# Message stage of a graph network: one read per three pairs, sums one group later, indices loaded by fours, bucket positions as two bf16 parts

**Profile.** How to read it: one execution, slowest core, us unless ns; L and a number is a source line. 1 busy time by engine, 2 the same in 40 slices (tenths; PEclk the granted TensorE clock), 3 DMA queues, 4 the chain that set the end, 5 groups by cost and what they waited for, 6 DMA issues and landing times. The chain is left out here.

```text
span 5428.5 us, 118933 instructions
## 1 busy us (share of the span) xinstructions
PE 3745.2 (69%) x23756; PEld 2779.1 (51%) x23757; DVE 3453.1 (64%) x10166; ACT 2635.8 (49%) x6674; POOL 3379.9 (62%) x3384
## 2 busy tenths in 40 slices
PE   1366676777777777777665457777777777777774
PEld 1254454666665666666555434444444444444442
DVE  3665556778777777777655665555555555555555
ACT  0111111334333333443564257677777777777774
POOL 2037777677777777777300077777777777777771
PEclk8587878999999999999998755555555555555555
DMA  3565534786687767776555533333333333333334
GB/s 108 124 144 131 116 89 124 182 190 163 161 191 186 170 160 159 160 159 157 148 155 137 128 82 76 76 80 74 74 79 74 74 78 74 77 74 74 79 73 108
DMA packets 585091, 646.65 MB, mean 119 GB/s; under 512 B 109233, under 2 KB 518642, under 8 KB 584632
## 3 DMA queue, kind: packets, MB, share of 16 engines
q1 hardware_dynamic: 413279, 396.10, 31.3%
q0 software_dynamic: 107328, 215.37, 15.5%
q10 hardware_dynamic: 64153, 32.28, 2.4%
HBM read 459.60 MB, written 196.53 MB: 121 GB/s over the span
## 5 line engine op out<-in xcount | busy, mean ns | idle before, releaser
L1154 POOL DMA_INDIRECT message_rows<-m_rows,m_place x1664 | 1727.3, 1038 | 597.9 <-issue 509.7
L1561 POOL DMA_INDIRECT g_rows<-h_rows,g_place x1664 | 1610.8, 968 | 586.6 <-issue 424.1
L1730 PE MATMUL g_ps<-g_rows,g_member 128*128 128x129 f32 x3328 | 1204.8, 494 | 446.4 <-DVE acc L1662 240.9
L1730 PEld LDWEIGHTS g_ps<-g_rows,g_member 128*128 128x128 f32 x3328 | 830.8, 311 | 744.5 <-issue 360.1
L1085 PE MATMUL m_ps_sum<-m_back,m_match 128*128 128x128 f32 x4992 | 685.8, 288 | 463.9 <-ACT m_match L1126 458.4
L1115 ACT COPY m_rows<-m_ps_rows 128x512 f32<-128x512 f32 x416 | 243.6, 585 | 1539.4 <-PE m_ps_rows L1068 956.9
L1085 PEld LDWEIGHTS m_ps_sum<-m_back,m_match 128*128 128x128 f32 x4992 | 607.8, 196 | 528.4 <-issue 377.6
L1800 ACT ACTIVATE g_member<-g_away,g_weight,g_minus 128x128 f32<-128x128 f32 x1664 | 820.1, 493 | 61.0 <-PE g_ps L1730 0.4
L1662 DVE SCALAR_TENSOR_TENSOR acc<-acc,g_shrink,g_ps 128x129 f32 x1664 | 577.6, 347 | 395.9 <-DVE acc L1662 208.8
L1795 ACT ACTIVATE g_away<-iota,dst_cols 128x128 f32<-128x128 f32 x1664 | 644.9, 388 | 0.0
L1010 DVE TENSOR_TENSOR sum_rows<-sum_rows,m_ps_sum 128x128 f32 x1248 | 358.7, 287 | 352.8 <-PE m_ps_sum L1085 206.0
(11 more groups left out here) (275 smaller groups left out, 4796.7 us busy)
## 6 DMA issues: line engine op xcount, KB each, us to landing
m_back<-message_rows SPq DMA_DIRECT2D x1248, 129.0 KB
m_wide<-item_dst SPq DMA_DIRECT2D x416, 128.0 KB
g_wide<-item_dst SPq DMA_DIRECT2D x104, 512.0 KB
message_rows<-zero SPq DMA_DIRECT2D x392, 129.0 KB, 4.8
m_high<-item_high SPq DMA_DIRECT2D x416, 87.0 KB
message_rows<-m_rows,m_place POOLq DMA_INDIRECT x1664
g_rows<-h_rows,g_place POOLq DMA_INDIRECT x1664
pre_rows<-sum_rows ACTq DMA_DIRECT2D x14, 448.0 KB, 6.5
```

The source lines that it names most:

```text
L1154: pool.indirect_dma_start(k.table_d[:], bass.IndirectOffsetOnAxis(place[:, r, t:t + 1], 0), rows[:, r, t, :], None, bounds_check=SPOTS - 1 ...
L1561: pool.indirect_dma_start(rows[:, r, j, 1:D + 2], None, k.h1_d[:], bass.IndirectOffsetOnAxis(place[:, r, j:j + 1], 0)).then_inc(row_in[r], 16)
L1730: pe.matmul(ps[:, j % BANKS, 0:D + 1], member[:, j % SLOTS], rows[:, r, j, 0:D + 1], start=True, stop=True).then_inc(summed, 1)
```

**Old kernel.**

| | us |
|---|---|
| time, median of 3 runs | 5391.46 (5389.07 to 5396.03) |
| the profiled execution's own time | 5430.26 |
| its span | 5428.5 |
| TensorE busy | 3745.2 (69%) |
| VectorE busy | 3453.1 (64%) |
| GpSimd busy | 3379.9 (62%) |
| ScalarE busy | 2635.8 (49%) |

**Computes.**

```python
def _L0_gnn_ref(x, edge_index, Wn_w, Wn_b, Wg_w, Wg_b, Wa_w, Wa_b):
    row, col = (edge_index[0], edge_index[1])
    x_col = x[col]
    alpha = jax.nn.sigmoid(x_col @ Wa_w + Wa_b)
    neigh = x_col * alpha
    aggr = jax.ops.segment_sum(neigh, row, num_segments=x.shape[0])
    return jnp.tanh(x @ Wn_w + Wn_b + (aggr @ Wg_w + Wg_b))
...
edge_index = jnp.stack([src, dst])           # edges are sorted by dst
h = jnp.maximum(_layernorm(x, axis=-1), 0.0)
x = x + _L0_gnn_ref(h, edge_index, ...)
h = jnp.maximum(_layernorm(x, axis=-1), 0.0)
x = x + _L1_gnn_ref(h, ..., src, dst, edge_type_460)   # attention over dst
```

**Change tried.** In the message stage:
- one DMA reads the three pairs of a group (they lie next to each other) instead of three; the table gets three spare pairs at its end, and two pairs behind each part's last bucket are cleared before the stage, since a read of three may run past it;
- `sum_up` runs one group later on TensorE, and `add` two groups behind `choose` on VectorE;
- `wide` and `high` get four buffers instead of two, and are fetched four groups ahead; register loads for places and tiles are made once per four groups;
- bucket positions, counted from the middle of a part, are kept as a bf16 part `high_part` (a rounded copy, made by ScalarE) and the rest `low_part`; TensorE adds them into its sums with bf16 identity matmuls in `count` and `before` in place of one f32 matmul in `before`; `src_tile` is bf16.

```diff
 # clears, before the stage (SyncE)
+            for end in load_numbers(nc, mybir.EngineType.SP, k.end_at[:], SPOTS - 2 * ALIGN):
+                sp.dma_start(k.table_d[bass.ds(end, 2 * ALIGN), :].rearrange("(q p j) d -> p q (j d)", p=P, j=2),
+                             bc(k.zero[:].unsqueeze(1), [P, 2, 2 * WIDE])).then_inc(ended, 16)
+            sp.wait_ge(ended, 16 * PARTS)
...
 # SyncE
             def bring(i, r):
-                g, s = RING * i + r, r % 2
-                wait(sp, members, g - 1)
-                wait(sp, picks, g - 1)
-                sp.dma_start(wide[:, s], group(dsts, g).partition_broadcast(P)).then_inc(wide_in[s], 16)
...
-            def fetch(i, r):
-                h = RING * i + r
-                at = load_numbers(nc, mybir.EngineType.SP, row_of[:, pairs(h)], SPOTS)
-                wait(sp, totals, PG * (h - RING + 1))
-                for q in range(PG):
-                    sp.dma_start(back[:, r, q], k.table_d[bass.ds(at[q], ALIGN), :].rearrange("(p j) d -> p (j d)", j=2)
-                                 ).then_inc(back_in[r], 16)
+                g = RING * i + r
+                wait(sp, members, g - RING + 1)
+                wait(sp, picks, g - RING + 1)
+                sp.dma_start(wide[:, r], group(dsts, g).partition_broadcast(P)).then_inc(wide_in[r], 16)
...
+            def places_of(i):
+                return load_numbers(nc, mybir.EngineType.SP, row_of[:, bass.ds(i * RING, RING), 0], SPOTS)
+
+            def fetch(i, r, at):
+                wait(sp, totals, PG * (RING * (i - 1) + r + 1))
+                sp.dma_start(back[:, r], k.table_d[bass.ds(at[r], PG * ALIGN), :].rearrange("(q p j) d -> p q (j d)", p=P, j=2)
+                             ).then_inc(back_in[r], 16)
...
 # VectorE
             def move_on(g, s, n):
-                dve.wait_ge(counted, g + 1)
+                dve.wait_ge(headed, g + 1)
                 wait(dve, ranked, g)
-                dve.tensor_tensor(k.base[:, 1 - s], k.base[:, s], ps_count[:, 0:TILES], ALU.add).then_inc(based, 1)
+                dve.tensor_tensor(low_part[:, 1 - s], ps_count[:, 0:TILES], high_part[:, 1 - s], ALU.subtract).then_inc(based, 1)
...
+            def homes(h, n):
+                return load_numbers(nc, mybir.EngineType.DVE, tile_of[:, bass.ds(h * PG, n * PG)], TILES - 1)
+
-            def add(h, s):
-                tiles = load_numbers(nc, mybir.EngineType.DVE, tile_of[:, pairs(h)], TILES - 1)
+            def add(h, s, tiles):
                 dve.wait_ge(totals, PG * (h + 1))
...
             with dve.Fori(LATE, SUMS) as i:
+                tiles = homes(RING * i - 2, RING)
                 for r in range(RING):
                     choose(i, r)
-                    add(RING * i + r - 1, (r - 1) % 2)
+                    add(RING * i + r - 2, r % 2, tiles[PG * r:])
...
 # TensorE
             def count(g, s, n):
                 pe.wait_ge(hots, 2 * g + 1)
-                pe.wait_ge(based, g + n + 1)
+                pe.wait_ge(based, g + 2 * n + 2)
+                pe.matmul(ps_count[:, 0:TILES], k.identb[:], high_part[:, s], start=True, stop=False)
+                pe.matmul(ps_count[:, 0:TILES], k.identb[:], low_part[:, s], start=False, stop=False)
...
             def before(g, s):
                 rank = both[:, s, :, 0:TILES]
-                pe.matmul(rank, k.ident[:], bc(k.base[:, s].unsqueeze(1), [P, W, TILES]), start=True, stop=False)
+                pe.matmul(rank, k.identb[:], bc(high_part[:, s].unsqueeze(1), [P, W, TILES]), start=True, stop=False)
+                pe.matmul(rank, k.identb[:], bc(low_part[:, s].unsqueeze(1), [P, W, TILES]), start=False, stop=False)
...
-                    if sums:
-                        sum_up(i - LAG, r)
+                    h = RING * (i - LAG) + r
+                    if sums and not (isinstance(h, int) and h == 0):
+                        sum_up(h - 1, (r - 1) % RING)
...
 # ScalarE
+            def head(g, s):
+                act.wait_ge(counted, g + 1)
+                wait(act, ranked, g)
+                act.copy(high_part[:, 1 - s], ps_count[:, 0:TILES]).then_inc(headed, 1)
+
             def step(i, sums):
                 for r in range(RING):
+                    head(RING * i + r, r % 2)
                     send(i, r)
```

More of the change, by code:

```diff
@@ L44 @@
 FILLS = 7
+HALF = PAIRS * ALIGN // 2
+assert HALF < 2 ** 16
 PB = -(-PAIRS // P)
@@ L476, in _ @@
             act.wait_ge(k.zeroed, 1)
-            act.dma_start(k.table_d[SPOTS:SPOTS + ALIGN, :].rearrange("(p j) d -> p (j d)", j=2),
-                          k.zero[:]).then_inc(k.emptied, 16)
+            act.dma_start(k.table_d[SPOTS:SPOTS + PG * ALIGN, :].rearrange("(q p j) d -> p q (j d)", p=P, j=2),
+                          bc(k.zero[:].unsqueeze(1), [P, PG, 2 * WIDE])).then_inc(k.emptied, 16)
             act.dma_start(k.x_d[NODES:NODES_P, :], k.zero[0:NODES_P - NODES, 0:D]).then_inc(k.x_copied, 16)
@@ L587, in _ @@
             link_up(dve.tensor_tensor(need[:], upto[:], need[:], ALU.subtract))
+            link_up(dve.tensor_scalar(k.begin[:], need[:], float(ALIGN), float(HALF), ALU.mult, ALU.subtract))
             for n in range(PARTS):
-                link_up(dve.tensor_scalar(k.begin[:, n], need[:, n], float(ALIGN), float(n * PAIRS * ALIGN), ALU.mult, ALU.add))
-            link_up(dve.tensor_tensor(k.fill_at[:].rearrange("a (r t) -> a r t", r=PARTS), k.begin[0:1], total[0:1, :, 0:TILES], ALU.add))
+                link_up(dve.scalar_tensor_tensor(k.fill_at[:, n * TILES:(n + 1) * TILES], k.begin[0:1, n], float(n * PAIRS * ALIGN + HALF),
+                                                 total[0:1, n, 0:TILES], ALU.add, ALU.add))
             for n in range(PARTS):
@@ L595, in _ @@
                 link_up(dve.tensor_scalar(place[:, n], pair_no[:], float(n * PAIRS), float(ALIGN), ALU.add, ALU.mult))
+            for n in range(PARTS):
+                link_up(dve.tensor_scalar(k.end_at[:, n:n + 1], upto[0:1, n, TILES - 1:TILES], float(n * PAIRS), float(ALIGN), ALU.add, ALU.mult))
             link_up(dve.tensor_scalar(pair_rows[:, 0], found_tile[:], float(TILES - 1), None, ALU.min))
@@ L647, in stage_nodes0 @@
         psM = c.ps("n_psM", [P, 8, 2, D])
-        filled = c.sem("n_filled")
+        filled, ended = c.sem("n_filled"), c.sem("n_ended")
         held, noted, wts, zeroed, tail_in, bias_in, biased = (
@@ L849, in stage_messages0 @@
         RING = 4
-        wide = c.sb("m_wide", [P, 2, W * P], BF16)
+        wide = c.sb("m_wide", [P, RING, W * P], BF16)
         member = c.sb("m_member", [P, 2, W, P])
@@ L857, in stage_messages0 @@
         rows = c.sb("m_rows", [P, RING, W, WIDE])
-        high = c.sb("m_high", [STACK, 2, W * P], BF16)
+        high = c.sb("m_high", [STACK, RING, W * P], BF16)
         pick = c.sb("m_pick", [STACK, 2, W * P], BF16)
@@ L868, in stage_messages0 @@
         chunks = back[:].rearrange("p r q (j d) -> p r (q j) d", j=2)
-        wide_in = [c.sem("m_wide_in0"), c.sem("m_wide_in1")]
+        wide_in = [c.sem(f"m_wide_in{r}") for r in range(RING)]
         members, hots, picks, ranked, read, spots, places, types, masked, summed, rowed, counted = (
@@ L872, in stage_messages0 @@
                                       "summed", "rowed", "counted"))
-        based = c.sem("m_based")
+        high_part = c.sb("m_high_part", [P, 2, TILES], BF16)
+        low_part = c.sb("m_low_part", [P, 2, TILES], BF16)
+        based, headed = c.sem("m_based"), c.sem("m_headed")
         landed = [c.sem(f"m_landed{r}") for r in range(RING)]
@@ L897, in stage_messages0 @@
         tile_of = k.pair_row[0:1, 0].rearrange("a r p -> a (r p)")
-        row_of = k.pair_row[0:1, 1].rearrange("a r p -> a (r p)")
+        row_of = k.pair_row[0:1, 1].rearrange("a r (g q) -> a (r g) q", q=PG)
         @block.sync
@@ L902, in bring @@
             def bring(i, r):
-                g, s = RING * i + r, r % 2
-                wait(sp, members, g - 1)
-                wait(sp, picks, g - 1)
-                sp.dma_start(wide[:, s], group(dsts, g).partition_broadcast(P)).then_inc(wide_in[s], 16)
-                sp.dma_start(high[:, s], group(highs, g).partition_broadcast(STACK)).then_inc(wide_in[s], 16)
-            def fetch(i, r):
-                h = RING * i + r
-                at = load_numbers(nc, mybir.EngineType.SP, row_of[:, pairs(h)], SPOTS)
-                wait(sp, totals, PG * (h - RING + 1))
-                for q in range(PG):
-                    sp.dma_start(back[:, r, q], k.table_d[bass.ds(at[q], ALIGN), :].rearrange("(p j) d -> p (j d)", j=2)
-                                 ).then_inc(back_in[r], 16)
+                g = RING * i + r
+                wait(sp, members, g - RING + 1)
+                wait(sp, picks, g - RING + 1)
+                sp.dma_start(wide[:, r], group(dsts, g).partition_broadcast(P)).then_inc(wide_in[r], 16)
+                sp.dma_start(high[:, r], group(highs, g).partition_broadcast(STACK)).then_inc(wide_in[r], 16)
+            def places_of(i):
```

(78 more changed lines are left out.)

**Outcome.** Change in run time: +2.4%.

The changed kernel takes 5519.27 us (median of 4 runs, 5518.75 to 5522.07) against 5392.98 us for the kernel before: ratio 1.0236, 95% interval 1.0218 to 1.0253. That is 126 us slower.

A forecast was written before the change was run, and what follows sets the result against it. The prediction took GpSimd's indirect scatters to set the message stage's pace; 60 us from waits for positions plus 35 us from the tail minus 2 us gave 93 us, so 5298 us, between 5235 and 5350.

The forecast's parts named there:

- That scatters on GpSimd set the pace, and that only their waits for positions, 60 of some 79 us, could be won: Message stage: GpSimd's 1,664 scatters set the pace; only the 78.9 us wait for positions from VectorE is winnable, 60 us taken.
- That VectorE's loads for four groups at once would cut the 0.62 us ahead of each group's adds to about 0.3 in the closing loop, 35 us: Tail after the last scatter, 108 groups: later sums and registers loaded for four groups cut 0.62 us to about 0.3, 35 us.
- That batching the loads bears only on the closing loop: Message stage: register loads for four groups at once were counted only in the tail's 35 us, not while scatters run.
- That it would end slower, about 5500 us, if the lighter TensorE lost its clock and became the bound: Message stage: at the low clock TensorE's work would exceed 6 us per group, time about 5500 us; chance of slower 0.09.
- That a busier VectorE may stretch the scatters: Message stage: busier VectorE may lengthen scatters, mean 1038 ns already above median; hence 60 us taken of about 79.
- That the four clears before the stage cost up to 10 us: Before the message stage: the four extra clears cost 0 to 10 us; 2 us subtracted in the sum.

**Why the prediction was wrong.**

The main cause, outright: once per four groups VectorE loads twelve tile numbers in one piece. The run of numbers starts off a multiple of four, and the load takes 2.88 us. It stands at the head of the step, ahead of the matrices on which TensorE depends. With the loads put back to three per group and all else of the change kept, the kernel took 5297.26 us, against 5519.27 with the change and about 5393 before. With the same one load kept at its place, but begun at a multiple of four numbers and sixteen long, it took 5264.12 us (kernel before there: 5408.65).

- **That scatters on GpSimd set the pace, and that only their waits for positions, 60 of some 79 us, could be won: near in size for the rest of the change, but partly by luck.** With the loads by group the scatters ran over 2222.5 us instead of 2293.2, which is 71 us. The waits for positions fell by 46.5 us (78.9 to 32.4); GpSimd's issue time, which the prediction held fixed, fell by 43.9 (509.7 to 465.8) and the scatters' own time by 12, and the waits for message rows rose by 31.5 (9.0 to 40.5). In the change as made GpSimd no longer set the pace, VectorE's step of 23.7 us did (22.0 us per sixteen scatters before): GpSimd waited 126.9 us for positions and 129.2 us for rows, 256 us instead of 88 (78.9 and 9.0), while its issue time fell from 509.7 to 443.8. 168 - 66 = 102 us, which is by how much the scatters took longer.
- **That VectorE's loads for four groups at once would cut the 0.62 us ahead of each group's adds to about 0.3 in the closing loop, 35 us: this is the step that failed.** It took for granted that one load of twelve is cheaper than four of three. Measured: 0.756 us for three, 2.876 us for twelve, about the same per number. In the closing loop VectorE stood still for 3.21 us per four groups where four times 0.62 had been 2.5, TensorE's granted clock was 0.80 (2760 to 3020 us) where it had been 1.00 (2660 to 2900 us in the kernel before), and the loop took 301.6 us instead of 271.9. With the loads by group it took 237.4 us, 34.5 us less than before; that this is the forecast 35 is chance, for the forecast counted the load for four groups in, and this kernel has none.
- **That batching the loads bears only on the closing loop: the same step, and the greater part of the miss.** In the scatter part of the kernel before, the load of a group's three numbers stood just ahead of its adds, where VectorE waited for the sums anyway. Without any loads of tile numbers, all sums added to three fixed tiles, the scatters took 2232 us, so by group the loads cost nothing there. At one time, and ahead of everything else in the step, they cost 173 us (2395.3 against 2222.5). 128 us of that went away when the same load was moved behind the first group's matrices (2267.6 us).
- **That it would end slower, about 5500 us, if the lighter TensorE lost its clock and became the bound: the clock fell, but not for that reason, and not as far.** That 5519 lies near 5500 is chance: TensorE was busy 444 of 600 us and was not the bound. From 1700 to 2300 us it was granted 0.86 instead of 0.98. With the positions put back to f32 it was 0.87 and the time 5525.10 us; with bf16 positions and loads by group it was 0.96. In one step the trace shows 3.81 us of idle time on TensorE, then 4.4 us at 0.50 of full clock, that is 1.2 GHz, while it was busy for 4.22 of them. The Trainium skill, "TensorE: Matmul & The Clock Gate", section "HAM oscillation — how this bites in real kernels", tells of bursts that begin at the low clock each time because a wait stands between them; this trace agrees: the granted clock falls in each step from 1200 to 2700 us. The price here is VectorE's wait for the sums behind it, 107.2 us in 63 steps from 1200 to 2700 us, 1.7 us each.
- **That a busier VectorE may stretch the scatters: not seen.** In the kernel with loads by group VectorE was busy 481 of 600 us instead of 473, the scatters' median stayed at 978 ns, and their mean fell from 1038 to 1031 ns.
- **That the four clears before the stage cost up to 10 us: not seen.** The first scatter started at 344.6 us instead of 348.0.

The profile of the kernel before has rows for the loads of VectorE's sequencer, 756 ns for three numbers, and 1108 ns for sixteen of another array. The first, multiplied by four, would have warned; the second would have promised about 1 us for twelve, so the two together called for a trial. The prediction read the idle time ahead of the adds, which is only what stands out of a load, and not the load.

**What to carry to other kernels.**

Before register loads are batched, look up what one takes in the sequencer's rows, and multiply by the numbers, not by the loads; then try a start at a multiple of four numbers and a length of whole fours, even if some loaded numbers are thrown away (2.88 us for twelve, 1.12 us for sixteen). With three numbers at a time the start gained nothing here. A load that stands in many small pieces beside waits can be free, and in one piece at the head of a step it can stop the engine that feeds the others. Put such a piece behind the instructions that others wait for, and read the price from the engines that run dry, their clock included, not from the idle time of the one that loads.

**What the runs showed that was not expected.**

- A load of numbers from on-chip memory into VectorE's registers took about 0.24 us per number (2876 ns for twelve) from a start that is not a multiple of four numbers, and 0.07 us per number (1122 ns for sixteen) from one that is, in the same array and at the same place in the program. Six numbers took 1408 ns from a start of the first kind and 841 ns from the beginning of the array. Three numbers took as long from either (762 ns from a multiple of four, 746 to 749 ns otherwise), while TensorE's loads of four numbers of another array, from a multiple of four, took 333 ns. That only whole fours go faster would fit all of these, but no run tried it by itself, nor twelve numbers from a multiple of four. The Trainium skill, "Runtime: NRT & Kernel Launch", section "Instruction fetch mechanics", gives about 200 ns per register even for many at once, of loads from off-chip memory; the twelve here are near that, the sixteen at a third of it.
- The kernel with sixteen numbers at once was faster than the one with three per group: 0.9729 of the kernel before against 0.9826, intervals apart. The two were timed on different chips, each against the kernel before there. Its closing loop took 219.9 us instead of 237.4 and its scatters 2216.8 instead of 2222.5, which is 23 us; the ratios differ by some 52 us, and the rest was not followed up.
